# K and V of six of eight blocks by seven block products, with sums of x made on GpSimd

### What is the reference?

```python
B, S, E, H, G = (2, 4096, 2048, 16, 4)
D = E // H                                               # 128
q = einsum('bse,hed->bhsd', x, Wq) + bq
k = einsum('bse,ged->bgsd', x, Wk) + bk                  # 4 groups of 128 columns
v = einsum('bse,ged->bgsd', x, Wv) + bv
scores = einsum('bhqd,bhkd->bhqk', q, repeat(k, 4)) / sqrt(D)
attn = softmax(where(causal, -inf, scores))
h1 = layernorm(x + einsum('bhqk,bhkd->bhqd', attn, repeat(v, 4)))
u = fwht(h1 * SU_ug) / 64
a = silu(u @ W_gate.T * s_gate) * (u @ W_up.T * s_up)    # 8192 wide
out = layernorm(h1 + fwht(a * SU_dp) / 64 @ W_down.T * s_down)
```

### Which lines change?

For blocks 2 to 7, x (2048 rows of E by 512 tokens) and the weights (2048 by 512) are each cut into four blocks, and the eight products of blocks become seven, each of eight matmuls of 256 columns. One unit is such a set of seven, on four banks of PSUM; a block has two units for K and two for V, and units take turns on the two halves of PSUM. VectorE and ScalarE put the products together. Sums and differences of blocks of x (five per block, 2048 elements a partition each, the last two in place) are made by VectorE for block 2 and by GpSimd for blocks 3 to 7; those of the weights are made once by VectorE. GpSimd also issues the loads of x, between the sums. The load of the x of the queries is cut in three, the last two late in the stage, and the constants of the Hadamard transform are made after this stage in place of within it.

```diff
+        xs = [vb(O_XL[(b + 1) % 3], KC * 512) for b in range(NBLK)]
+        xsum = [[vb(O_XSUM + (3 * i + k) * 4 * K1, 8 * 256) for k in range(3)] for i in (1, 0)]
+        ksum = [vb(O_KSUM + k * 4 * K1, 8 * 256) for k in range(3)]
+        vsum = [vb(O_VSUM, 8 * 256), a_b[:, :].bitcast(BF16), wmt[:, :]]
...
+        def blocks(m, h=2):
+            m3 = m.rearrange("p (c t) -> p c t", c=KC)
+            return m3[:, 0:8, 0:256], m3[:, 0:8, 256:512], m3[:, 8:16, 0:256], m3[:, 8:16, 256:512]
+        def x_sum_list(b):
+            B11, B12, B21, B22 = blocks(xs[b])
+            x1, x6, x7 = (k.rearrange("p (c t) -> p c t", c=8) for k in xsum[b % 2])
+            return [(x1, B11, B22, ALU.add), (x6, B11, B12, ALU.add), (x7, B21, B22, ALU.add),
+                    (B21, B21, B11, ALU.subtract), (B12, B12, B22, ALU.subtract)]
+        def kv_base(u):
+            return 32 * (u // 4) + (0, 6, 12, 22)[u % 4]
...
+            def kv_set_free(u, m):
+                bk = {M1: 0, M6: 2, M4: 1, M5: 3}[m]
+                if u == 0:
+                    pe.wait_ge("v_done", 5 + bk)
+                elif u > 1:
+                    if u % 4 < 2:
+                        at = {M1: V11, M6: VF, M4: V21, M5: V12}[m]
+                    else:
+                        at = {M1: C11, M6: CF, M4: CG, M5: C22}[m]
+                        if m in (M4, M5):
+                            pe.wait_ge("k_edge", 4 * (u // 4) + 2 * (u % 2) + (m == M4) + 2 * (m == M5))
+                    pe.wait_ge("kv_comb", kv_base(u - 2) + at)
+            def kv_product(bk, weights, moving, start):
+                for j in range(8):
+                    inst = mm(bank(bk, 0, 256), weights(j), moving(j), start and j == 0, j == 7)
+                inst.then_inc(sem["kv_product"], 1)
+            def cut(m, lo, at, w):
+                return lambda j: m[:, (lo + j) * 512 + at:(lo + j) * 512 + at + w]
+            def cut_sum(m, at, w):
+                return lambda j: m[:, j * 256 + at:j * 256 + at + w]
+            def k_unit(u, b, pair):
+                x, (x1, x6, x7), z = xs[b], xsum[b % 2], 4 - 4 * (u % 2)
+                g0, g1, at = 256 * pair, 256 * pair + 128, 128 * pair
+                n = 5 * (b - 2)
+                pe.wait_ge("wk_sums", 5)
+                pe.wait_ge("x_sums", n + 1)
+                kv_set_free(u, M1)
+                kv_product(z, cut_sum(ksum[0], at, 128), cut_sum(x1, 0, 256), True)
+                pe.wait_ge("x_sums", n + 2)
+                kv_set_free(u, M6)
+                kv_product(z + 2, cut(wk_sb, 0, g1, 128), cut_sum(x6, 0, 256), True)
+                pe.wait_ge("x_sums", n + 4)
+                kv_set_free(u, M4)
+                kv_product(z + 1, cut(wk_sb, 8, g1, 128), cut(x, 8, 0, 256), True)
+                kv_set_free(u, M5)
+                kv_product(z + 3, cut_sum(ksum[1], at, 128), cut(x, 8, 256, 256), True)
+                pe.wait_ge("k_copy1", 2 * (b - 2) + pair + 1)
+                kv_product(z, cut(wk_sb, 8, g0, 128), cut_sum(x7, 0, 256), False)
+                pe.wait_ge("k_copy4", 2 * (b - 2) + pair + 1)
+                kv_product(z + 1, cut_sum(ksum[2], at, 128), cut(x, 0, 0, 256), False)
+                pe.wait_ge("x_sums", n + 5)
+                pe.wait_ge("kv_comb", kv_base(u) + CD)
+                kv_product(z + 3, cut(wk_sb, 0, g0, 128), cut(x, 0, 256, 256), False)
+            def v_unit(u, b, i):
+                x, (x1, x6, x7), z, at = xs[b], xsum[b % 2], 4 - 4 * (u % 2), 128 * i
+                pe.wait_ge("wv_sums", 5)
+                kv_set_free(u, M1)
+                kv_product(z, cut_sum(x1, at, 128), cut_sum(vsum[0], 0, 256), True)
+                kv_set_free(u, M6)
+                kv_product(z + 2, cut_sum(x6, at, 128), cut(wv_sb, 0, 256, 256), True)
+                kv_set_free(u, M4)
+                kv_product(z + 1, cut(x, 8, 256 + at, 128), cut_sum(vsum[2], 0, 256), True)
+                kv_set_free(u, M5)
+                kv_product(z + 3, cut(x, 8, at, 128), cut(wv_sb, 8, 256, 256), True)
+                pe.wait_ge("kv_comb", kv_base(u) + VN1)
+                kv_product(z, cut_sum(x7, at, 128), cut(wv_sb, 8, 0, 256), False)
+                pe.wait_ge("kv_comb", kv_base(u) + VN4)
+                kv_product(z + 1, cut(x, 0, 256 + at, 128), cut(wv_sb, 0, 0, 256), False)
+                pe.wait_ge("kv_comb", kv_base(u) + VD)
+                kv_product(z + 3, cut(x, 0, at, 128), cut_sum(vsum[1], 0, 256), False)
             for b in range(2, NBLK):
-                x = xs[b % 3]
-                pe.wait_ge(f"xk{b % 3}", 16 * ((b - 2) // 3 + 1))
-                for g in range(G):
-                    if b == 2:
-                        pe.wait_ge("v_done", g + 1)
-                    else:
-                        pe.wait_ge("k_done", 4 * (b - 1) + g + 1)
-                    for kc in range(KC):
-                        inst = k_mm(g, g, x, kc)
-                    inst.then_inc(sem["k_sum"], 1)
-                for tt in range(4):
-                    pe.wait_ge("v_done", 4 * (b - 1) + tt + 1)
-                    if (b, tt) == (5, 3):
-                        pe.wait_ge("hs_done", 1)
-                    for kc in range(KC):
-                        inst = v_mm(4 + tt, tt, x, kc)
-                    inst.then_inc(sem["v_sum"], 1)
...
-                    pe.wait_ge("xq", 16)
                     pe.wait_ge(f"wq{h % 2}", 16 * (h // 2 + 1))
-                    for kc in range(lo, hi):
+                    for k in range(lo, hi):
+                        kc = Q_ORDER[k]
+                        pe.wait_ge("xq_hi" if k < 8 else "xq_lo" if k < 14 else "xq_mid", 16)
                         inst = mm(bank(bk), wq_sb[h % 2][:, kc * 128:(kc + 1) * 128],
                                   xqb[:, kc * T + hf * HT: kc * T + hf * HT + HT],
-                                  kc == 0, kc == KC - 1)
+                                  k == 0, k == KC - 1)
...
+            pe.wait_ge("kv_comb", kv_base(NKV - 1))
             for hf in range(2):
                 side_run(("q", 0, hf), 0, KC)
+            pe.wait_ge("small", 9)
+            pe.wait_ge("const_bf", 80)
+            for h in range(8):
+                inst = mm(bank(4, 0, KC), supad[:, h * 128:(h + 1) * 128],
+                          h128[:, h * 16:(h + 1) * 16], h == 0, h == 7)
+            inst.then_inc(sem["hs_sum"], 1)
...
+            def k_weight_sums():
+                dv.wait_ge("k_sum", 8)
+                w = wk_sb.rearrange("p (c q h m) -> p c q h m", c=KC, q=2, h=2)
+                A11, A21 = w[:, 0:8, :, 0, :], w[:, 0:8, :, 1, :]
+                A12, A22 = w[:, 8:16, :, 0, :], w[:, 8:16, :, 1, :]
+                S = [k.rearrange("p (c q m) -> p c q m", c=8, q=2) for k in ksum]
+                v.tensor_tensor(S[0], A11, A22, ALU.add).then_inc(sem["wk_sums"], 1)
+                v.tensor_tensor(S[1], A11, A12, ALU.add).then_inc(sem["wk_sums"], 1)
+                v.tensor_tensor(S[2], A21, A22, ALU.add).then_inc(sem["wk_sums"], 1)
+                v.tensor_tensor(A21, A21, A11, ALU.subtract).then_inc(sem["wk_sums"], 1)
+                v.tensor_tensor(A12, A12, A22, ALU.subtract).then_inc(sem["wk_sums"], 1)
...
+            def v_weight_sums():
+                for q in range(len(VP)):
+                    dv.wait_ge(f"wv{q}", 16)
+                S = [k.rearrange("p (c t) -> p c t", c=8) for k in vsum]
+                v.tensor_tensor(S[0], w11, w22, ALU.add).then_inc(sem["wv_sums"], 1)
+                v.tensor_tensor(S[1], w12, w22, ALU.add).then_inc(sem["wv_sums"], 1)
+                v.tensor_tensor(S[2], w21, w11, ALU.add).then_inc(sem["wv_sums"], 1)
+            def v_weight_differences():
+                dv.wait_ge("v_sum", 8)
+                v.tensor_tensor(w12, w12, w11, ALU.subtract).then_inc(sem["wv_sums"], 1)
+                v.tensor_tensor(w21, w21, w22, ALU.subtract).then_inc(sem["wv_sums"], 1)
+            def x_sums_first():
+                for dst, p, q, op in x_sum_list(2):
+                    dv.wait_ge("xk0", 16)
+                    v.tensor_tensor(dst, p, q, op).then_inc(sem["x_sums"], 1)
+            def comb(u, n):
+                dv.wait_ge("kv_comb", kv_base(u) + n)
+            def k_unit(u, b, pair):
+                z, d, e_ = 4 - 4 * (u % 2), kvd[u % 2], kve[u % 2]
+                g0, g1, t0 = 2 * pair, 2 * pair + 1, b * 512
+                copies = 2 * (b - 2) + pair + 1
+                done = sem["kv_comb"]
+                dv.wait_ge("k_copy4", copies)
+                dv.wait_ge("kv_product", 7 * u + 4)
+                v.tensor_tensor(d, d, bank(z + 3, 0, 256), ALU.subtract).then_inc(done, 1)
+                dv.wait_ge("k_copy1", copies)
+                comb(u, CD)
+                v.tensor_tensor(e_, e_, d, ALU.add).then_inc(done, 1)
+                comb(u, CE)
+                v.tensor_tensor(e_, e_, bank(z + 2, 0, 256), ALU.add).then_inc(done, 1)
+                dv.wait_ge("kv_product", 7 * u + 5)
+                dv.wait_ge("k_bias", 16)
```

(188 more changed lines are left out.)

### What does the profiler show before the change?

One profiled execution on the slowest core, in us unless ns is written; L12 is line 12 of the kernel. 1 busy time (PEld: TensorE's weight loads), 2 busy tenths in 40 slices (PEclk: granted clock), 3 DMA queues, 4 the chain that ended last, 5 costly groups with the idle time before them and its releaser, 6 DMA issues.

```text
span 1949.8 us, 31692 instructions; the slowest of 8 cores (1943.4 to 1949.8 us)
## 1 busy us (share of the span) xinstructions
PE 1896.6 (97%) x11087; PEld 995.4 (51%) x11296; DVE 856.3 (44%) x1615; ACT 612.8 (31%) x869; POOL 257.1 (13%) x627
## 2 busy tenths in 40 slices
PE   6999999999998999999999999999999999999998
PEld 2444466666666444444444444444446644444457
DVE  0111133444345766666666666666635401103034
ACT  1010078888888112222222222222214300000003
POOL 2000023333334000000000000000001000000001
PEclk9999999999999999999999999999999999999999
DMA  9895033333323266666666666666668934746458
GB/s 152 143 159 97 1 88 77 77 88 78 79 66 71 55 112 108 108 108 105 103 103 104 108 108 106 106 107 103 104 87 200 192 89 74 164 86 151 87 146 265
DMA packets 92106, 212.86 MB, mean 109 GB/s; under 512 B 11888, under 2 KB 51824, under 8 KB 86000
## 3 DMA queue, kind: packets, MB, share of 16 engines
q0 software_dynamic: 34672, 148.55, 42.9%
q1 hardware_dynamic: 57280, 62.27, 15.2%
HBM read 301.12 MB, written 30.93 MB: 170 GB/s over the span
## 4 chain that ended last, share of the span: by engine, by line
PE 93%; DMA 3%; issue 1%; ACT 1%; DVE 1%; POOL 0%; SPq 0%; ACTq 0%; DVEq 0%; POOLq 0%
PE PS L489 93%; DMA scr_h<-wmt 1%; DMA AR<-WkT 1%; ACT AR L1217 1%; DMA AR<-wmt 1%; POOL AR L1300 0%; DVE AR L881 0%; DVE AR L942 0%; DVE mv L912 0%; DVE AR L842 0%; DVE AR L1130 0%; DVE stat L957 0%; ACT AR L1291 0%; POOL AR L1364 0%; DVE wmt L1103 0%
## 5 line engine op out<-in xcount | busy, mean ns | idle before, releaser
L489 PE MATMUL PS<-AR 128*128 128x512 bf16 (+2 forms) x10639 | 1851.6, 331 | 40.3 <-DMA AR<-WkT 14.6
L489 PEld LDWEIGHTS PS<-AR 128*128 128x128 bf16 x10832 | 957.9, 98 | 917.0 <-issue 59.6
L1217 ACT ACTIVATE AR<-PS,negc 128x1024 bf16<-128x1024 f32 (+7 forms) x384 | 323.0, 864 | 81.1 <-PE PS L489 67.4
L1364 POOL TENSOR_TENSOR AR<-AR,maskb 128x128 bf16<-128x128 bf16 x256 | 111.7, 438 | 189.4 <-ACT AR L1217 160.1
L1097 DVE TENSOR_TENSOR a_b<-PS,AR 128x512 f32<-128x512 f32 (+1 forms) x16 | 9.6, 622 | 288.4 <-PE PS L489 259.1
L842 DVE TENSOR_TENSOR AR<-PS,AR 128x512 bf16<-128x512 f32 x32 | 21.6, 689 | 212.0 <-PE PS L489 140.5
L1284 ACT ACT_TABLE_LOAD x1 | 1.3, 1283 | 353.8 <-DVE mv L1161 353.8
L1029 DVE TENSOR_TENSOR AR<-AR,PS 128x512 f32<-128x512 f32 x58 | 39.9, 687 | 158.5 <-PE PS L489 158.5
L1247 ACT COPY AR<-PS 128x512 f32<-128x512 f32 x58 | 33.6, 579 | 226.9 <-PE PS L489 226.9
L1229 ACT CAST a_b<-PS 128x512 bf16<-128x512 f32 x116 | 62.2, 589 | 89.5 <-PE PS L489 86.6
L1194 ACT ACTIVATE AR<-PS,bkc 128x512 bf16<-128x512 f32 x32 | 21.3, 687 | 174.1 <-PE PS L489 157.5
(11 more groups left out here) (93 smaller groups left out, 927.0 us busy)
## 6 DMA issues: line engine op xcount, KB each, us to landing
AR<-WupT POOLq DMA_DIRECT2D x64, 512.0 KB, 5.9
AR<-WgateT POOLq DMA_DIRECT2D x64, 512.0 KB, 7.6
AR<-WdownP POOLq DMA_DIRECT2D x32, 1024.0 KB, 9.7
AR<-xkv POOLq DMA_DIRECT2D x6, 2048.0 KB, 21.1
AR<-WqT POOLq DMA_DIRECT2D x16, 512.0 KB, 5.6
AR<-xtok SPq DMA_DIRECT2D x16, 512.0 KB, 3.2
scr_h<-AR SPq DMA_DIRECT2D x32, 256.0 KB, 2.3
out<-AR SPq DMA_DIRECT2D x16, 512.0 KB, 6.2
```

What stands on the lines that cost most here:

```text
L489: return nc.tensor.matmul(o, lhsT, rhs, start=start, stop=stop, skip_group_check=True)
L1217: a.activation(ebuf[:, :, cs:], sps[:, :, cs:], AF.Exp, bias=negc[:, 0:1], scale=INV_SQRT_D).then_inc(sem["exp"], 1)
L1364: g_.tensor_tensor(ebuf[:, :, cs:cs + 64], ebuf[:, :, cs:cs + 64], mask2, ALU.mult).then_inc(sem["mask"], 1)
```

### What were the times without the change?

| | before |
|---|---|
| time, median of 3 runs | 1953.25 us (1950.96 to 2100.98) |
| the profiled execution's own time | 1950.8 us |
| its span | 1949.8 us (8 cores: 1943.4 to 1949.8) |
| TensorE (PE) matmuls busy | 1896.6 us, 97% of the span |
| VectorE (DVE) busy | 856.3 us, 44% |
| ScalarE (ACT) busy | 612.8 us, 31% |
| GpSimd (POOL) busy | 257.1 us, 13% |
| chain of work that ended last | PE 93%, DMA 3%, the rest at most 1% each |

### Faster or slower?

Slower: a run takes 3.8% more time than it did.

The changed kernel takes 2025.53 us (median of 5 runs, 2024.79 to 2335.16) against 1953.25 us before, a ratio of 1.0378 with a 95% interval of 1.0364 to 1.0391. It is 72 us slower.

What follows compares the result with a forecast made beforehand. TensorE was taken to bound the K and V stage. The terms -20 (fewer products) + 2 (block 2 late) + 5 (block 3's wait) + 3 (chains, late x) made -10 us from 1953.25: 1943 us, range 1933 to 1962.

Steps and rivals of the forecast that it cites:

- Seven block products for eight: K and V stage, six blocks: 224 matmuls of 256 columns, 24.4 us a block against 27.7; six blocks lose 20 us.
- GpSimd's pace: Blocks 3 to 7: one sum of x takes 4.5 to 5 us, so 23 to 25 us a block, about TensorE's 24.4.
- the 5 us that block 3 was to wait for its fourth sum: Start of block 3: its x lands at 91 to 98 us, then GpSimd's sums make it wait some 5 us.
- strongest way to slower: Blocks 3 to 7: one GpSimd sum takes the full 7.0 us, five blocks come at 35 us each, about 1991 us.
- VectorE's longer chains and the late pieces of the queries' x: K and V stage: chains of up to ten operations in a 6.1 us unit, and late loads, may add 3 us.
- Block 2 two us late: Start of block 2: five VectorE sums of 1.1 us each precede the first V evictions, so it starts 2 us late.

### Why was the prediction wrong?

The forecast was 1943 us with 1933 to 1962 as its range; the kernel took 2025.53 us. The main cause: in each unit for K, VectorE adds two buffers that both lie in SBUF. In each of four blocks one such addition, 0.42 us by itself, stood 17.4 to 17.8 us behind GpSimd's sums of x. ScalarE's copy for the next unit stood behind it, TensorE waited for that copy, and so TensorE stood 59.2 us. With one operand of the addition moved to PSUM, and GpSimd's sums as they were, the kernel took 1955.23 us, 0.1 to 0.4% above before.

- Seven block products for eight, -20 us: right. With the operand in PSUM, 259 matmuls of 256 columns fill 28.00 us, 0.108 us each, as the 0.109 us that the forecast took from the end of the kernel before.
- GpSimd's pace, taken as 4.5 to 5 us a sum between bounds of 3.9 and 7.0: a little slower than it is. A sum takes 4.0 us (five in 20.07 us), and TensorE never waited for one, so the 5 us that block 3 was to wait for its fourth sum were not spent. That was in part luck, as block 2 came later than forecast: in a run with the operand in PSUM and block 2's wait down to 6.3 us, the fourth sum was done at 110.1 us and TensorE came to it at about 111.7 us. Had block 2 been only 2 us late there, block 3 would have waited some 3 us, an estimate from these figures (6.3 - 2 - 1.6). The forecast's strongest way to slower, 7.0 us a sum, was not what happened.
- VectorE's longer chains and the late pieces of the queries' x, 3 us together: this is the step that failed. The forecast priced VectorE's operations by their own length and looked for GpSimd's cost only in when its sums would be ready. It did not ask whether the two engines could run side by side. The late pieces cost 3.0 us of waiting; the chains, held behind GpSimd's sums, cost 59.2 us.
- Block 2 two us late: mis-sized, it was 16.1 us. The forecast counted block 2's own sums and the evictions and had no term for the eight sums of weights ahead of them. These were issued behind a small operation on V's biases that waited for the last constant until 75.05 us; with that operation put behind them (and the operand in PSUM) the wait was 6.3 us.
- Not in the sum: TensorE's granted clock. It had run at 1.00 of 2.4 GHz all through this stage before. While TensorE stood, and for a while after, the granted clock fell to about half (0.50 to 0.54), the 1.2 GHz level, as these windows of the changed kernel show (after the length come the busy times and counts of TensorE, its weight loads, VectorE, ScalarE and GpSimd; the granted clock is the third number from the end):

```profile
93.00:99.00 6.00, 5.62 (x35) 4.29 (x36) 6.00 (x5) 0.74 (x2) 4.55 (x2) 0.66 1.03 153
...
105.00:111.00 6.00, 5.95 (x30) 4.28 (x31) 5.47 (x5) 0.54 (x2) 6.00 (x2) 0.52 0.15 29
...
141.00:147.00 6.00, 0.00 (x0) 0.00 (x0) 6.00 (x1) 0.00 (x0) 6.00 (x3) 0.54 0.35 55
147.00:153.00 6.00, 0.52 (x3) 0.42 (x4) 4.52 (x6) 1.48 (x4) 2.38 (x1) 0.50 0.00 0
153.00:159.00 6.00, 6.00 (x47) 4.91 (x46) 2.86 (x7) 0.95 (x2) 0.00 (x0) 0.82 0.01 3
```

The 168 matmuls behind each of three long waits took 19.8 to 20.1 us where 0.109 us each makes 18.3, and the 312 behind the last one 35.7 where it makes 34.0, so 1.5 to 1.8 us are lost after each of the four, 6.5 us in all. In block 2, 35 matmuls in 5.62 us and 30 in 5.95 us stand for 52 and 55 at full clock, some 4.5 us. The terms then are -20 + 59.2 + 16.1 + 4.5 (TensorE waiting for the first K operation, behind two weight differences that were held beside GpSimd's sums too, 4.65 and 5.07 us for 1.2) + 0.8 (a wait for V's first operation) + 3.0 + 6.5 + 4.5 = 75 us, against spans that differ by 76 and times that differ by 72.

With the operand in PSUM and the operation on V's biases put behind block 2's sums, the time was 1942.87 us (ratio 0.9977, 0.9936 to 1.0017, so a gain over before is not shown). That it lies near the forecast is in part chance: the block products came as forecast, but 6.3 us ahead of block 2 and 6.5 us for the queries' x stand where 2 (block 2 late), 5 (block 3's wait) and 3 (chains and the queries' x) were put.

### What carries over to other kernels?

Before work is moved to GpSimd, list the VectorE operations that will run beside it and mark those with both operands in SBUF: here such an addition of 0.42 us became one of 17.4 us, and with one operand in PSUM it did not. Where an operand cannot be moved, a wait between GpSimd's instructions bounded the hold by one of them (4.03 us at most; the kernel then took 1.0044 times as long as before, and 1.0378 times without the wait). And in an engine's fixed order, put the operation whose data land last behind those whose data are there: one of 0.42 us held eight weight sums until 75 us.

### What did the runs show of the hardware?

- Beside the same sums of GpSimd, the same VectorE addition took 17.4 us with both operands in SBUF and 0.425 us with one of them in PSUM. The Trainium skill, SBUF — State Buffer, "Who interferes with whom", has this rule: a VectorE instruction with two SBUF inputs contends with a GpSimd instruction that reads SBUF, and one with at most one SBUF input, outside the 2-port modes, does not. The traces agree.
- With GpSimd's sums issued one at a time, the addition stood 4.03 us at most, one sum. Back to back, the addition that came at 132.30 us, 3.0 us into the first of five sums, waited for the other four as well, which began after it had come. The Trainium skill, SBUF — State Buffer, "Summary: rules for kernel authors", says that the second of the two to issue is blocked until the first has finished. The first case agrees with it; in the second it does not hold, and there the measurement decides.
- The hold was not always that long. In block 2 of the changed kernel, VectorE's two weight differences (4.65 and 5.07 us) and the first addition (3.76 us) each got in after one sum with more of the same back-to-back five to come, and the five then took 22.24 us for 20.07, two of them 5.0 us each for 4.0, as if GpSimd was held in its turn. How far into a sum the operation comes does not by itself decide it: the long holds began 2.6 to 3.0 us into the record of a sum, and on two other cores of the same execution additions that came 2.7 and 4.1 us into the first sum's record in block 2 got in right after that sum (they took 2.48 and 1.25 us). What decides it stays open.
- A GpSimd sum of two bf16 tensors of 128x2048 takes 4.04 us in the median, VectorE's 1.22 us in the mean with no GpSimd sum beside it.
